# Half of a convolution kernel's products moved ahead of the selection loop, and three reorderings in a projection stage

### Which function is being tuned?

```python
x = x + cross_attention(layernorm(x), ctx)        # 16 heads of 16; keys and values are projections of ctx
x = x + low_rank_attention(layernorm(x))
x = x + mixture_of_experts(layernorm(x))
x = x + L1_xattn(layernorm(x), ctx)               # 4 heads of 32
...
# within L1_xattn
scores = einsum('bthd,bghd->bhtg', x_text @ Wq, ctx @ Wk) / sqrt(32)
topv, topi = top_k(scores, 32)                    # the 32 best of 4096 keys
attn = zeros.at[..., topi].set(softmax(topv)); attn_mean = attn.mean(heads)
...
powers = exp(dtA[:, :, None] * arange(L))         # the state space kernel, 256 channels x 256 steps
K = 2.0 * einsum('dn,dnl->dl', dC, powers).real
y = convolution(x, K)
```

### Which lines change?

Half of `kernel_sixteenth`'s calls and two of the four kernel copies move from the loop into `prep_*`, and use banks 7 and 6; six calls stand ahead of the turning of `xt_` and two behind it. `query_product(2)`, which uses bank 6, waits for the second copy. In the projection, SyncE's key and query loads are issued one block later, ScalarE's token copies stand at the front of blocks 3 and 4 instead of at their end, and its table load for Exp follows block 8 instead of block 15.

```diff
--- before.py
+++ after.py
@@ -420,20 +420,19 @@
                 load_key_ones(sp, 0)
             if n in (5, 6):
                 store_queries(n - 5)
-            if n == 7:
+            if n == 8:
                 sp.wait_ge(*q_stored.at(16 * (1 + 4 * NSTK)))
                 load_pair_queries(sp, 0)
                 for j in range(2):
                     sp.wait_ge(*kparts_out[j].at(48 * (NBB // 2)))
-                pair_keys(0, 0)
-            if n in (8, 9, 10):
-                pair_keys(0, n - 7)
-            if n == 11:
+            if n in (8, 9, 10, 11):
+                pair_keys(0, n - 8)
+            if n == 12:
                 for p in (1, 2):
                     load_pair_queries(sp, p)
                 load_key_ones(sp, 1)
-            if n in (12, 13):
-                pair_keys(1, n - 12)
+            if n in (13, 14):
+                pair_keys(1, n - 13)
 
     def store_queries(mt):
         sp.wait_ge(*q_split.at(2 * mt + 2))
@@ -483,17 +482,18 @@
                 split_turned(n + 1)
             if n == 1:
                 norm_scalar(0)
+            if n in (3, 4):
+                act.wait_ge(*turned.at(n - 2))
+                xT_made.up(act.copy(xT[:, n - 3, :], bank[:, 7, :]))
             copy_values(n, 0)
             key_high(n, 0)
             key_high(n, 1)
             copy_values(n, 1)
             key_high(n, 2)
-            if n in (3, 4):
-                act.wait_ge(*turned.at(n - 2))
-                xT_made.up(act.copy(xT[:, n - 3, :], bank[:, 7, :]))
             if n in (7, 8):
                 next(s4, None)
-        act.preload_act_table(ACT.Exp)
+            if n == 8:
+                act.preload_act_table(ACT.Exp)
 
     def keys_pool():
         pool.wait_ge(*ident_made.at(1))
@@ -1753,8 +1753,13 @@
         xh_made1.up(pool.tensor_tensor(xh_[:, :, :], xh_[:, :, :], norm_in[:, 1:2, :].to_broadcast([P, NT, D]), ALU.add))
 
     def prep_tensor():
+        pe.wait_ge(*powers_made.at(1))
+        for at in range(6):
+            kernel_sixteenth(at, 7 - at // 4)
         pe.wait_ge(*ln_made.at(4 * 4))
         turn_tensor(tokens_of(xt_))
+        for at in range(6, 8):
+            kernel_sixteenth(at, 6)
         pe.wait_ge(*wq3_made.at(1))
         pe.wait_ge(*xT_made.at(10))
 
@@ -1780,6 +1785,8 @@
         norm_scalar(3)
         turn_scalar(4)
         norm_scalar(4)
+        for quarter in range(2):
+            copy_kernel(quarter, 7 - quarter)
 
     def prep_vector():
         norm_vector(xt_, x)
@@ -1988,12 +1995,12 @@
         query_product(1)
         piece("new", 0, 0)
         piece("new", 0, 1)
+        pe.wait_ge(*K_copied.at(2))
         query_product(2)
         pe.wait_ge(*q1_low.at(2))
         piece("new", 0, 2)
         piece("new", 0, 3)
         query_product(3)
-        pe.wait_ge(*powers_made.at(1))
         for g in range(4 * (NTL + 1)):
             s, k = g // 4, g % 4
             for what in pieces_of(s, k):
@@ -2003,9 +2010,9 @@
                     pe.wait_ge(*q1_low.at(H1))
                 sum_over(s - 1)
             if g == K_TURN:
-                for n in range(16):
-                    if n and n % 4 == 0:
-                        pe.wait_ge(*K_copied.at(n // 4))
+                for n in range(8, 16):
+                    if n == 12:
+                        pe.wait_ge(*K_copied.at(3))
                     kernel_sixteenth(n, K_BANK)
                 pe.wait_ge(*minus_made.at(1))
             if g - 1 in quads:
@@ -2099,7 +2106,7 @@
                         exps(t, piece)
                 if 4 * s + k == K_TURN:
                     minus_made.up(act.activation(minus[:, :], identb[:, :], ACT.Identity, scale=-1.0))
-                    for quarter in range(4):
+                    for quarter in range(2, 4):
                         copy_kernel(quarter, K_BANK)
                 if 1 <= s < NTL:
                     if k % 2:
```

### What did one profiled run look like?

How to read it: one execution, slowest core, us unless ns; L and a number is a source line. 1 busy time by engine, 2 the same in 40 slices (tenths; PEclk the granted TensorE clock), 3 DMA queues, 4 the chain that set the end, 5 groups by cost and what they waited for, 6 DMA issues and landing times. The chain is left out here.

```text
span 1045.1 us, 21000 instructions
## 1 busy us (share of the span) xinstructions
PE 915.0 (88%) x7731; PEld 570.3 (55%) x7731; DVE 797.4 (76%) x1671; ACT 669.2 (64%) x1077; POOL 342.1 (33%) x367
## 2 busy tenths in 40 slices
PE   6998989999999999996889977858887778898777
PEld 5887754444444444443548864723464556735545
DVE  4675879999999999942457987998877776379267
ACT  4654448888888888884445435179999999401222
POOL 2332268889950000000122531007373643000021
PEclk9999979999999999998899997676889999998979
DMA  7777953323333332300313219120354225780000
GB/s 207 273 247 265 324 187 80 85 81 82 86 81 82 84 80 82 81 1 9 116 41 91 83 38 238 33 66 1 97 157 129 61 61 167 240 206 18 1 1 21
DMA packets 99353, 111.87 MB, mean 107 GB/s; under 512 B 26674, under 2 KB 75746, under 8 KB 99250
## 3 DMA queue, kind: packets, MB, share of 16 engines
q1 hardware_dynamic: 98770, 110.19, 36.0%
q10 hardware_dynamic: 480, 0.33, 0.1%
HBM read 80.95 MB, written 29.43 MB: 106 GB/s over the span
## 5 line engine op out<-in xcount | busy, mean ns | idle before, releaser
L1041 ACT ACTIVATE pT<-bank 128x512 f32<-128x512 f32 x512 | 278.4, 597 | 54.3 <-PE bank L956 33.8
L1064 DVE TENSOR_REDUCE rmax<-bank 128x2 f32<-128x1024 f32 x240 | 291.0, 1224 | 9.4 <-PE bank L916 7.7
L971 PE MATMUL bank<-pT,V 128*17 128x256 f32 x2048 | 162.2, 389 | 4.3 <-ACT oT L1047 4.1
L1948 PE MATMUL bank<-K1s,qs 97*128 97x512 f32 x256 | 113.0, 545 | 34.7 <-ACT work L2072 13.6
L956 PEld LDWEIGHTS bank<-qs,ks 49*128 49x128 f32 x960 | 72.0, 185 | 98.9 <-ACT pT L1041 90.0
L956 PE MATMUL bank<-qs,ks 49*128 49x256 f32 x960 | 120.9, 329 | 1.8 <-ACT pT L1041 0.2
L2237 POOL TENSOR_TENSOR total<-total,work 128x1024 f32<-128x1024 f32 x40 | 94.9, 2379 | 33.9 <-ACT work L2072 33.0
L916 PE MATMUL bank<-ks,qs 49*128 49x512 f32 x480 | 97.5, 403 | 0.5 <-DVE rmax L1064 0.4
L1948 PEld LDWEIGHTS bank<-K1s,qs 97*128 97x128 f32 x256 | 53.4, 219 | 52.2 <-issue 37.3
L2132 DVE MAX8 cand<-work 128x8 f32<-128x128 f32 x384 | 76.4, 277 | 0.0
L971 PEld LDWEIGHTS bank<-pT,V 128*17 128x17 f32 x2048 | 34.5, 95 | 67.4 <-ACT pT L1041 52.0
(11 more groups left out here) (477 smaller groups left out, 1850.6 us busy)
## 6 DMA issues: line engine op xcount, KB each, us to landing
k_parts_d<-kparts SPq DMA_DIRECT2D x48, 512.0 KB, 4.4
ks<-k_parts_d SPq DMA_DIRECT2D x360, 64.0 KB, 2.2
K1s<-k_parts_d SPq DMA_DIRECT2D x96, 128.0 KB
cn<-in_ctx SPq DMA_DIRECT2D x32, 384.0 KB, 3.7
cx<-in_ctx SPq DMA_DIRECT2D x16, 384.0 KB, 4.1
w<-in_L_ffn_w SPq DMA_DIRECT2D x32, 128.0 KB, 2.7
w2e<-in_L_ffn_w SPq DMA_DIRECT2D x16, 128.0 KB, 2.5
W<-in_L_xattn_W SPq DMA_DIRECT2D x2, 1024.0 KB, 7.6
```

Of the source, the lines that this page charges most:

```text
L971: t = pe.matmul(bank[32 * c:32 * c + VW, 7, a * S:(a + 1) * S], V[:, b * NCH + 4 * g + c, h, :], pT[:, (at + 2 * (c // 2) + a) % 8, c % 2 ...
L1041: p_made.up(act.activation(pT[:, at % 8, :], bank[:, 4 + (at + 1) % 3, :], ACT.Exp))
L1064: max_read.up(dve.tensor_reduce(rmax[p % 2][:, :, qt, c], bank[:, b0:b0 + 2, :], AX.X, ALU.max))
L1948: m = pe.matmul(bank[:, b0 + c, :], qs1[0:NROW1, b * H1 + h, q], K1s[h][0:NROW1, keys], start=True, stop=(what == "new"))
```

### How fast was the old version?

| what | value |
|---|---|
| time, median of 3 runs | 1051.41 us (1049.64 to 1053.46) |
| time of the profiled execution | 1046.39 us |
| its span | 1045.1 us |
| PE busy | 915.0 us (88%) |
| DVE busy | 797.4 us (76%) |
| ACT busy | 669.2 us (64%) |
| stretch 621 to 634 us: PE busy, DVE busy, granted clock | 6.81 us, 8.26 us, 0.61 |
| stretch 648 to 664 us: PE busy, DVE busy, ACT busy, clock | 12.10 us, 15.09 us, 1.03 us, 0.50 |
| stretch 664 to 680 us: PE busy, DVE busy, ACT busy, clock | 13.50 us, 15.90 us, 2.10 us, 0.78 |

### Faster or slower?

Run time went up by 0.55%.

The changed kernel took 1057.87 us (median of 10 runs, 1052.99 to 1063.02) against 1051.91 us of the kernel before on the same chip (median of 10, 1048.88 to 1060.74). The ratio is 1.0055, 95% interval 1.0029 to 1.0081: slower by 5.8 us, with an interval of 3.0 to 8.5. The profiled execution took 1054.01 us with a span of 1052.7 us.

A forecast was written before the change was run, and what follows sets the result against it. It took VectorE's exact search to bound the loop, and the products moved ahead to be on the chain. From 1051.4 us, plus 7.4 for the move, minus 2.8 for the projection, it forecast 1056.0 us, range 1051 to 1061.

The forecast's parts named there:

- Its main reading: First pass of the selection loop: VectorE's exact search bounds it, not TensorE; the place ahead that receives products is on the chain.
- three reasons for a gain in the projection: Projection: earlier token copy saves TensorE's 1.2 us wait, Exp load moves to slack, SyncE stops blocking on stores; together 2.8 us.
- Nothing comes back in the loop: Selection loop: taking out half of the products gives TensorE some 15 us of idle time and the end almost nothing.
- The size of the loss: Ahead of the loop: the queries, and with them the whole VectorE chain, move by 7.4 us.
- Six calls ahead: Before the turning of the tokens: six sixteenths take 9.5 us against 4.5 us free on TensorE, 5.0 us too much.
- The two calls behind the turning: Between turning and first query product: they take 3.2 us where some 0.8 us was a gap, 2.4 us more.
- the way to the other side: Small products speed the query products to half of 5.79 us, and the projection returns more: about 1050 us; no own chance.
- Its third reason: Projection: SyncE stops blocking on stores at block 7; part of the 2.8 us given to the three moves together.

### Why was the prediction right?

The forecast was 1056.0 us, 4.6 us slower than before; measured were 1057.87 us, 5.8 us slower by the ratio. Its main reading held. Its sum comes close in part by luck: it put the calls at some 2 us less than they cost and left out a gain of 1.2 us that made up for half of it. Of its three reasons for a gain in the projection two are seen in the traces.

**The main cause of the measured time.** Six of the eight product calls stand in TensorE's order ahead of the turning of the normed tokens. VectorE had those tokens ready 4.6 us behind the barrier, and TensorE came to them at 10.5 us; the whole chain of turning, query products, scores and maxima moved with it, 8.2 us in all. With two calls ahead of the turning, none behind it, the other six left out and everything else of the move in place, the kernel took 1051.62 us, the time of before (ratio 1.0008, interval 0.9973 to 1.0043). With the full move alone it took 1058.83 us (1.0083, 1.0048 to 1.0118).

**Nothing comes back in the loop: right.** The prediction read that VectorE's exact search over all 4096 columns for tile 0, 32 us long, runs beside the products in the selection loop and ends after them. With 12 of the 16 calls left out of the loop the time stayed (ratio 1.0003, 0.9976 to 1.0031). In the changed kernel the freed time is one wait: ScalarE's wait for the end of the search went from 3.8 to 19.5 us. And with the search taken out of both, the move made the kernel faster, 1038.41 (4 runs) against 1046.36 us. By these runs the move gains where no tile calls for the exact search, and loses on this data. The Trainium skill, Perfetto Trace Analysis, Optimization Strategies, has it that "In general, the goal is to keep the Matmul engine as high-utilization as possible"; it goes on that the engines that block the critical path are the ones to optimize. This case shows why the second half matters: TensorE's idle 4.5 us were filled and overfilled, and the kernel got slower. The time freed in exchange lay beside a VectorE that in the kernel before was busy for 15.90 of the 16 us from 664 to 680 us.

**The size of the loss: 7.4 us foretold, 8.2 in the trace.** Three terms. Six calls ahead were put at 5.0 us too long and were 6.0: a call took 1.75 us rather than 1.6, TensorE standing still in places where the trace names nothing that it waits for, 0.79 us in one of them. The two calls behind the turning were put at 2.4 us and cost 3.4: they took 5.0 us instead of 3.2, with 1.69 us of standing still, and a turning 0.9 us shorter than before hid part of it. In the trace of the move alone they cost 2.3. The third term was left out of the sum and named only as the way to the other side: the query products ran faster behind the small ones. The granted clock was 1.00 from 638 us on, 2 us behind the first query product; in the kernel before it was 0.50 up to 633 us, 4 us behind it. This gave back 1.2 us (first query product to first MAX8, 6.2 us against 7.4). The prediction's way to the other side had 2.9 us here; even with them its own sum would have been 1053.1 us (1051.4 + 7.4 - 2.8 - 2.9), not the 1050 it gave, and the projection would have had to return 3 us more.

**The projection: 2.8 us foretold, 2.3 measured, with no change just inside the interval.** With the reorderings alone the kernel took 1048.83 against 1051.58 us (0.9978, 0.9956 to 1.0001). TensorE's wait of 1.2 us for the token copy and the table load of 1.28 us at the end of the stage went as the prediction said, 2.5 us together. Its third reason, that SyncE stops blocking on stores, was true, but its worth isn't shown: TensorE's wait of 3.40 us for a context block went, and a wait of 3.38 us for the first keys took its place, 90 us into the kernel.

### What carries over to other kernels?

Before work is moved out of a stretch, look at what ends last there, and whether the data decides it: here one tile's branch on VectorE, taken once in 16 tiles, hid all of the work that was moved. Before work is put into a gap, take the gap's length from the instruction that ends it and count the work against it by the slowest rate the trace has: a gap of 4.5 us took two calls at no cost, and six calls of 1.75 us pushed the first link of a serial chain back by 6 us. When a load is delayed to free a queue, look for its first reader.

### What did the runs show of the hardware?

The small products (64 rows, 8 x 32 results, from weights of 64 x 8) do not go by TensorE's clock. In the kernel before a quarter of them, four of the 16 calls, took 6.3 us between ScalarE's first and second kernel copy, where the granted clock was 0.50 (1.2 GHz throughout, 656 to 664 us), and 6.3 us again between the third and fourth, where it was 0.79; the quarter between them took 6.7 us at 0.77. The large matmuls do: in the changed kernel the eight turnings took 1.10 us, the clock being 0.97 from 624 to 630 us, against 1.97 us in the kernel before, where TensorE had been idle for 6.2 us and the clock was 0.50 from 626 to 629 us. The Trainium skill, TensorE: Matmul & The Clock Gate, "What's actually happening", says that the throttled state is the default and that activity releases it; these two turnings agree.

A third one does not. With the move alone the same six calls ran ahead of the turning, TensorE was busy for 9.4 of the 10 us from 624 to 634 us and the clock was 1.00, and yet it fell to 0.53 from 634 to 635 us and 0.50 from 635 to 637 us, and the turning took 1.94 us. In the kernel before the small products ran at 0.50 throughout from 656 to 664 us, with TensorE busy for 6.86 of the 8 us. So these small products neither bring the fast clock nor hold it reliably; what tells the stretches apart isn't shown.

A ScalarE table load cost nothing that is seen where its engine had slack. At the edge between projection and attention the load of 1.28 us stood between the last key copy and the first exponential; moved to the middle of the projection, it left the first exponential to follow that copy at once. Another of 1.28 us did no harm beside a query product: barrier to first MAX8 took 14.7 us with it, 14.6 before.
